# A ring of 72 chunks in place of 48, filled by 15 loads in place of 18

## What was changed

The ring has 72 chunks. Four loads of 24 chunks come first, then 20, 16 and 12, and then the same eight small loads. Nothing else is changed; the code that issues and awaits the loads reads both constants.

```diff
-RING_CHUNKS = 48
+RING_CHUNKS = 72
 RING_ROUNDS = RING_CHUNKS // ROUND
...
 PIECES = []
-for _n in (16, 16, 16) * 2 + (16, 13, 10, 9) + (8, 6, 4, 3, 2, 2, 1, 1):
+for _n in (24, 24, 24) + (24, 20, 16, 12) + (8, 6, 4, 3, 2, 2, 1, 1):
     PIECES.append(Piece(PIECES[-1].end if PIECES else 0, _n))
```

## The program it belongs to

```python
N_DEC, N_MOV, N_CAT, N_PER, N_COM = (12, 7500, 32, 12500, 2500)
...
decades = d @ W_dec
decades = _norm_rows(decades, jnp.sum(d, axis=1))
movies = m @ W_mov
decades = _norm_rows(decades, jnp.sum(m, axis=1))
categories = _norm_rows(c @ W_cat, jnp.sum(c, axis=1))
persons = _norm_rows(p @ W_per, jnp.sum(p, axis=1))
companies = _norm_rows(q @ W_com, jnp.sum(q, axis=1))
return jnp.concatenate([decades, movies, categories, persons, companies], axis=1)
```

## Baseline

| | before |
|---|---|
| time, median of 3 runs (lowest to highest) | 132.0 us (131.84 to 132.06) |
| the profiled execution: time, span of its instructions | 131.33 us, 129.1 us |
| TensorE matmul busy | 98.1 us (76%) |
| TensorE weight load busy (beside the matmuls) | 95.2 us (74%) |
| VectorE, ScalarE, GpSimd busy | 62.6, 63.8, 59.3 us |
| DMA queue: packets, bytes, share of 16 engines | 3632, 52.70 MB, 96.4% |
| chain that ended last: loads of the ring, matmuls L316 | 51%, 26% of the span |

### Its profile

The page is one execution under the profiler, slowest core; times in us unless marked ns, Lnnn a source line. Parts: engine busy times, 40 slices in busy tenths (PEclk is TensorE's granted clock), DMA queues, the critical chain, the costliest instruction groups (busy, mean ns, idle before and its releaser), DMA issues.

```text
span 129.1 us, 8297 instructions
## 1 busy us (share of the span) xinstructions
PE 98.1 (76%) x2793; PEld 95.2 (74%) x2793; DVE 62.6 (49%) x196; ACT 63.8 (49%) x179; POOL 59.3 (46%) x194
## 2 busy tenths in 40 slices
PE   1019918995696995993895749889998969799990
PEld 0029918994696994992894749889998969699980
DVE  0010065464363763660453766467575736466542
ACT  3070022564574673670565617467575636467550
POOL 4000021564374674670563517466576646467540
PEclk9999965799999999999599999999999999999999
DMA  3989989889899899898898998999899999999963
GB/s 105 496 365 491 423 365 537 377 365 548 365 400 514 365 514 400 365 548 365 365 548 365 434 480 365 480 445 436 352 457 423 411 451 387 441 414 408 401 230 122
DMA packets 3632, 52.70 MB, mean 408 GB/s; under 512 B 416, under 2 KB 1056, under 8 KB 1840
## 3 DMA queue, kind: packets, MB, share of 16 engines
q1 hardware_dynamic: 3632, 52.70, 96.4%
HBM read 52.04 MB, written 0.66 MB: 408 GB/s over the span
## 4 chain that ended last, share of the span: by engine, by line
DMA 56%; PE 32%; issue 3%; DVE 3%; ACT 2%; POOL 1%; SPq 0%; POOLq 0%; ACTq 0%; DVEq 0%
DMA ring<-x_piece 51%; PE main_ps L316 26%; DMA first<-x_first 4%; PE b_ps L308 4%; PE a_ps L308 2%; POOL weights L202 1%; ACT main_ps L227 1%; ACT short_floats L211 0%; DVE inverse L251 0%; DVE divisor L250 0%; DVE main_ps L281 0%; DVE result_category L254 0%; DVE decade_mean L254 0%; DVE result_person L254 0%; DVE is_zero L249 0%
## 5 line engine op out<-in xcount | busy, mean ns | idle before, releaser
L316 PE MATMUL main_ps<-weights,floats 128*64 128x65 f32 x2736 | 89.6, 229 | 19.2 <-POOL weights L202 10.3
L316 PEld LDWEIGHTS main_ps<-weights,floats 128*64 128x64 f32 x2736 | 87.2, 142 | 21.6 <-POOL weights L202 11.7
L202 POOL COPY weights<-ring 128x64 f32 x171 | 58.0, 343 | 64.6 <-SPq L152 31.2
L218 ACT CAST floats<-ring 128x192 f32 x171 | 58.5, 352 | 55.8 <-SPq L152 24.8
L267 DVE CAST floats<-ring 128x320 f32 x171 | 56.5, 340 | 46.5 <-PE main_ps L316 21.9
L308 PE MATMUL a_ps<-first_weights,first_floats 128*128 128x195 f32 x8 | 2.9, 548 | 7.5 <-ACT short_floats L211 7.5
L308 PEld LDWEIGHTS a_ps<-first_weights,first_floats 128*128 128x128 f32 x8 | 2.5, 330 | 7.8 <-issue 7.8
L281 DVE COPY main_ps<-b_ps 128x260 f32<-128x260 f32 x1 | 0.4, 437 | 9.6 <-PE b_ps L308 9.6
L209 ACT CAST first_floats<-first 128x2048 f32<-128x2048 int32 x1 | 1.9, 1898 | 4.5 <-DMA first<-x_first 4.5
L308 PEld LDWEIGHTS b_ps<-first_weights,first_floats 128*128 128x128 f32 x24 | 4.0, 254 | 0.0
L308 PE MATMUL b_ps<-first_weights,first_floats 128*128 128x65 f32 (+1 forms) x24 | 3.8, 331 | 0.0
(11 more groups left out here) (34 smaller groups left out, 8.3 us busy)
## 6 DMA issues: line engine op xcount, KB each, us to landing
ring<-x_piece SPq DMA_DIRECT2D x7, 4608.0 KB, 22.6
ring<-x_piece SPq DMA_DIRECT2D x1, 3744.0 KB, 20.4
ring<-x_piece SPq DMA_DIRECT2D x1, 2880.0 KB, 19.8
ring<-x_piece SPq DMA_DIRECT2D x1, 2592.0 KB, 21.6
ring<-x_piece SPq DMA_DIRECT2D x1, 2304.0 KB, 21.9
ring<-x_piece SPq DMA_DIRECT2D x1, 1728.0 KB, 23.1
first<-x_first SPq DMA_DIRECT2D x1, 1280.0 KB, 5.7
ring<-x_piece SPq DMA_DIRECT2D x1, 1152.0 KB, 23.6
```

Of the source, the lines that this page charges most:

```text
L202: nc.gpsimd.tensor_copy(slot_weights[s][:, 0:FACTORS], ring[:, r % RING_ROUNDS, s * CHUNK:s * CHUNK + FACTORS].bitcast(F32)).then_inc(read ...
L218: nc.scalar.copy(slot_floats[s][:, BY_DVE:BATCH], ring[:, r % RING_ROUNDS, s * CHUNK + FACTORS + BY_DVE:(s + 1) * CHUNK]).then_inc(ready[s ...
L316: last = nc.tensor.matmul(main_ps[h:h + FACTORS, j, :], idx[:, j * P + h:j * P + h + FACTORS], w, start=False, stop=False, skip_group_chec ...
```

## A guess before measuring

Loads were taken to bind before. With a low clock matmuls end at 126.7 us against 125.94, without it at 125.4; allowing for tail catch-up, +0.3 us was taken between these: 132.3 us, range 131.6 to 133.2.

## Measured

New time over old: 1.0126, so slower.

The kernel became slower. The ratio to the kernel before is 1.0126 (95% interval 1.0103 to 1.015); the medians are 133.62 us (131.95 to 135.7, 22 runs) and 131.33 us (131.13 to 132.3, 22 runs). The ratio leaves a few disturbed executions out, the medians do not, so the two differ a little; 1.0126 times 131.33 is 133.0 us.

What follows compares the result with a forecast made beforehand.

Steps and rivals of the forecast that it cites:

- the loads bind before: Stretch where the change acts: loads set the time, 0.683 us a chunk landing against TensorE's 0.51 us a chunk.
- the larger fourth load make TensorE late: Load of 24 chunks from chunk 96 back: 16.4 us to land, 12.2 us to multiply, TensorE ending it at 87.9 us.
- a low clock fall into that stretch: At the fourth load, conditionally: granted clock 0.83 after a long idle time, making 11 chunks 1.3 us slower.
- the stream behind it become TensorE's: Behind the fourth load, with the low clock: TensorE's 75 chunks (38.3 us) and last one (0.5) end at 126.7 us.
- The landing: Fourth load, ending with chunk 96 in the prediction's count: lands near 72.2 us.
- the 1.3 us for the low clock: After a long idle time: 11 chunks took 6.93 us, 1.3 us more than at 0.51 us a chunk.
- the idle time before a load of 24 chunks: TensorE's wait for the next landing: grows from some 2.8 us to 4.2 us, with a low clock possible after it.
- 87.9 us for the end of the fourth load's work: TensorE's end of the fourth load: 72.2 + 0.6 + 12.2 + 1.55 + 1.3 = 87.9 us.
- the pace behind the fourth load: 75 chunks behind the fourth load need 38.3 us, the last one 0.5, giving 126.7 us against 125.94 before.
- 0.46 us a chunk: Tail: faster pace, from 156 matmuls of 16 a chunk in 4.5 us, catching up part of the delay.
- The saved loads: Last landing: three loads fewer, about 0.07 us each beyond their bytes, bring it some 0.2 us sooner.
- two slopes: Landings in the chain of waits: 0.683 us a chunk over three large loads, 0.692 over eight small ones.

## Review

### Why the prediction was right in its direction and too small in its size

**The main cause.** The kernel became slower because TensorE, behind the fourth load, has more delay than slack. That load of 24 chunks lands as a whole at 71.98 us. Chunk 72, until then part of a load that landed at 61.31, has to wait for it, and TensorE reaches chunk 75 5.45 us later than before. Then come the wait at the end of movie (1.57 us) and the wait for VectorE's finishing (2.24 us), both about as long as before, and a stretch at a granted clock of 0.62, which adds 1.53 us to 15 chunks (8.96 in place of 7.43 us). Chunk 96 starts at 90.81 us, 6.28 us later than before. The 76 chunks from there on take 37.24 us without a break, where the kernel before took 41.41 us, so 2.11 us of the delay stay: the matmuls end at 128.05 in place of 125.94 us. With only the fourth load cut into two of 12 chunks the kernel took 131.62 us, 0.9984 of the kernel before (0.9955 to 1.0013), and the loss was gone.

**The mechanism was forecast and held in the main.** The prediction had the loads bind before, the larger fourth load make TensorE late, a low clock fall into that stretch, and the stream behind it become TensorE's. All four are in the trace. The landing was forecast at 72.2 us (71.98 measured), and the 1.3 us for the low clock compare with 1.53 in the rows and with 1.35 at the end of the run that moved VectorE's finishing away. The low clock came by another way than forecast, though. The prediction saw it behind the idle time before a load of 24 chunks, put at 4.2 us. Ahead of the third load this was so (4.49 us idle, then a clock of 0.50 from 56 to 59 us), but there it cost nothing, since TensorE was through before the fourth load landed. Ahead of the fourth load TensorE was idle for only 2.40 us and the clock stayed at 1.00; it fell 8.5 us later, behind the wait for VectorE. That a low clock of about the forecast cost still met the fourth load is partly luck.

**The time was too small.** The forecast was +0.3 us on the 132.0 us then known for the kernel before: 132.3 us, with 133.2 as the upper end. The ratio of 1.0126 is worth 1.65 us at 131.33 us, the median of the 22 executions measured beside the change. 133.0 us, the ratio's value, is inside the range; the plain median of 133.62 is above it. It is inside by luck: the kernel before came out 0.67 us below the base of the forecast, and a loss of 1.65 us is more than the 1.2 us that the range allowed above that base.

**The step that failed first: a wait was left out of the sum.** The prediction gave TensorE 87.9 us for the end of the fourth load's work: 72.2 for the landing, 0.6 to the first matmul, 12.2 to multiply 24 chunks, 1.55 for the pause at the end of movie and 1.3 for the low clock. The work ended at 90.15 us (81.19 plus 8.96), 2.25 us later. VectorE's finishing stands behind chunk 80 in the kernel before too, where TensorE waited 2.42 us for it. The load now puts chunk 80 behind the late landing, and the wait (2.24 us) is on the path. With this finishing left out, all else being the change, the kernel took 131.11 us, 0.9957 of the kernel before (0.9919 to 0.9995). A second, smaller term was left out as well: SyncE announces the fifth load only when its wait on TensorE's progress is over, and TensorE idles for another 0.65 us until chunk 96 starts at 90.81. The kernel before has an idle time at this place too (1.11 us).

**The second: the pace behind the fourth load.** For the 75 chunks behind it and the last one the prediction took 38.8 us, at 0.51 us a chunk, and got 126.7 us. They took 37.24 us, 0.49 us a chunk (1216 records in one piece of the chain). The 1.56 us between hid a part of what was missing: 126.7 + 2.25 + 0.66 - 1.56 gives the 128.05 us measured. Against this 126.7 us the prediction then let TensorE win back more, at 0.46 us a chunk from 156 records in a stretch of 4.5 us, and so came down to +0.3 us. That pace does not exist. The counts show that records that reach over an edge of a window are counted in it whole: twelve adjoining windows of 3 us from 92 to 128 us in the profile after add up to 1261 records, where a single window over the same 36 us counts 1184. With 37.2 us for the 76 chunks, any start of chunk 96 later than about 88.3 us (the 125.5 us that the landings allow, less 37.2) shows at the end. The change is 2.5 us past that, and this is the difference between its 128.05 us and the 125.46 us without the finishing and 125.56 us with the split load, where the landings decide.

**The saved loads are not shown.** The forecast was 0.2 us for three loads, from two slopes that give 0.08 us a load and not 0.07. The last landing in the chain is at 122.48 us before, 122.11 with two loads fewer and 122.03 with three fewer, but it is at 122.25 with one load more (the ring of 72 with small loads; one execution each). So the 0.4 us cannot be put down to the number of loads. In the change nothing waits for the last landing. The Trainium skill, "DMA: Bandwidth & Descriptors", section "Bandwidth", says to make transfers at least 1 MiB for three quarters of the peak or more. The loads of 16 chunks held 4.5 MiB each already, and the trace agrees that little is left there: 0.45 us at most for three loads fewer.

**What was ruled out.** The later start of the stream (23.66 in place of 19.93 us) is not the cause: the kernel with the split fourth load keeps it and shows no loss. The larger ring is not the cause: with 72 chunks and small loads the kernel took 131.71 us, 1.0009 of the kernel before (0.9972 to 1.0046).

**The clock.** In the change the granted clock fell after a stretch of 11 us (70 to 81 us) in which TensorE was busy for 4.98 us; the kernel with the split load was busy for 6.07 us in the same stretch and kept 1.00. The levels are 0.50 (as from 56 to 59 us in the change) and 1.00, 1.2 and 2.4 GHz. The Trainium skill, "TensorE: Matmul & The Clock Gate", section "Part 1: The HAM clock gate (the "warmup" mystery)", says that the throttled state is the default and that activity lifts it; the trace agrees, with 0.62 in the 4.5 us after that thin stretch and 1.00 from 85 us on. What decides between the two runs cannot be told from them alone, since the clock also differed between executions of one kernel.

### What to carry to other kernels

When a consumer hears of a load only as a whole, its size sets when the first piece of it can be used: count, from each landing, all waits that the consumer meets until the slack ahead of the end is used up, not only the transfer itself. Where the consumer has fixed pauses at known places (here chunks 75 and 81), a load that landed well before them cost nothing, while one that landed just ahead of them added to them, and the clock fell on top. An idle time or a low clock counts only where no later landing covers it: 4.49 us ahead of the third load did no harm. Take the pace of an engine from a long piece of the chain, not from the count of records in a short window.

### What the runs showed of the hardware that was not expected

The low clock came behind three idle times of 2.40, 1.57 and 2.24 us close together, none of them as long as the 4.49 us after which it had been low before. With the last of them moved away by 30 chunks the profiled execution did not have it; that the three together bring it is likely and not shown. It also is not the same in every execution: of 22 executions of the change, two had a mean clock of 0.934 and spans of 129.7 and 129.8 us, where the fourteen at 0.922 had 131.0 to 131.7.

Where the landings bind, a lower mean clock does not go with a longer span. In the kernel before, executions with a mean clock of 0.947 had spans from 128.8 us, and one with 0.981 had 130.3 us.
